# Depthwise q/k tiles from sixteen shifted copies, and both ends reordered

## What was changed

Depthwise tiles 0 and 1 get sixteen shifted copies (4 row shifts x 4 column shifts) of 8 channels each, and one matmul for each of 16 groups, into four column groups of 32. Tile 2 keeps eight copies and two passes. The number of tap loads at the start goes from 24 to 84, and the loads of statistics move behind the copies in the first steps. At the end, outputs 10 and 11 move behind the last chunk's softmax inputs; outputs 12 to 15 get buffers of their own for results, squares and residuals; VectorE takes a third of their evacuation and the last sum of squares, and ln2_w moves into its last multiplication.

```diff
+ONE_PASS = (0,1,)
+CG1 = 8
+NG1 = 16
+COMBOS1 = [(s, e) for s in range(4) for e in range(4)]
+EARLY1 = [u for u in range(16) if COMBOS1[u][0] < 3]
+LATE1 = [u for u in range(16) if COMBOS1[u][0] == 3]
+ORDERS = {
+    -3: "mean",
+    -2: "var@0 mean@1 c0 c1 c2 var@1 c3 c4",
+    -1: "c0 mean c1 c2 var@2 c3 c4",
+    0: "d0 d1 T0 d2 T1 c0 T2 c1 c2 mean gram c3 c4",
+    CH - 2: "d0 d1 T0 d2 T1 T2 gram",
+    CH - 1: "d0 d1 T0 d2 T1 T2 gram",
+    CH: "n o0@10 rk o1@10 o0@11 at o1@11 ovar@10 ovar@11",
+    CH + 1: "o0@12 o1@12 o0@13 ovar@12 o1@13 o0@14 ovar@13 o1@14 o0@15 ovar@14 o1@15 ovar@15",
+}
...
             def replicate(e, t, which):
-                for u in which:
+                if t in ONE_PASS:
+                    for u in ((EARLY1, LATE1, EARLY1 + LATE1)[which]):
+                        s, col = COMBOS1[u]
+                        at = (2 * (1 - s % 2) + 1 - col % 2) * PLANE + (s // 2) * QP + col // 2
+                        sp.dma_start(P3[t][u:128:16, :, 0:RUN - 1], Yq[t][:, e % 2, at:at + RUN - 1]).then_inc(rep_in[t], 16)
+                    return
+                for u in (EARLY, LATE, EARLY + LATE)[which]:
...
-            for d in STEPS:
+            for d in range(FIRST_STEP, CH):
                 e = d + 1
                 for t in range(NQ):
...
-                    if t == 0 and stats_of(d + 1):
+                    if t == 0 and d >= 0 and stats_of(d + 1):
                         load_stats(stats_of(d + 1))
...
+                if d < 0:
+                    load_stats(stats_of(d + 1))
...
+            load_residual(CH - 3)
+            load_residual(CH - 2)
+            store(CH - 6)
+            load_residual(CH - 1)
+            for q in range(CH - 5, CH):
+                store(q)
...
-            def depthwise(d, tok, t):
-                pe.wait_ge(rep_in[t], REP * (d + 1))
+            def depthwise(tok):
+                _, t, c = tok
+                pe.wait_ge(rep_in[t], REPS[t] * (c + 1))
...
+                if t in ONE_PASS:
+                    first = NG1 * ONE_PASS.index(t)
+                    for p in range(4):
+                        for i in range(4):
+                            g = 4 * p + i
+                            last = nc.tensor.matmul(dst[32 * i:32 * i + 32, PX * p:PX * p + PX], wdw1[:, first + g, :],
+                                                    P3[t][:, g, :].rearrange("p (a e) -> p a e", e=QP)[:, :, 0:32],
+                                                    start=True, stop=True, tile_position=(0, 32 * i))
+                    last.then_inc(dw_done, 1)
+                    return
...
+            def take_output(q):
+                dve.wait_ge(o_mm, 2 * q + 1)
+                if q == CH - 1:
+                    dve.wait_ge(fin_done, 11)
+                ob, ps = out_bufs(q)[0], slot_of(("o", 0, q))
+                nc.vector.tensor_copy(ob[:, 0], ps[:, 0:HN]).then_inc(ow_v, 1)
+                dve.wait_ge(ow_v, 2 * (q - LATE_OUT) + 1)
+                nc.vector.tensor_tensor(out_bufs(q)[1][:, 0], ob[:, 0], ps[:, 0:HN], ALU.mult).then_inc(ow_v, 1)
...
+            for stage in range(8):
+                softmax(B - 1, stage)
+            finish(CH - 6)
+            take_output(CH - 4)
+            finish(CH - 5)
+            take_output(CH - 3)
+            finish(CH - 4)
+            take_output(CH - 2)
+            finish(CH - 3)
+            take_output(CH - 1)
+            finish(CH - 2)
+            sum_out(CH - 1)
+            finish(CH - 1)
```

More of the change, by code:

```diff
@@ L41, with in_range @@
 REP = 16 * len(COMBOS)
-PAIRS = [(0, 0), (1, 0), (0, 1), (1, 1), (2, 1), (1, 2), (2, 2)]
[L43 to L63, removed]
+ONE_PASS = (0,1,)
[4 more added lines that the diff above has]
+LATE1 = [u for u in range(16) if COMBOS1[u][0] == 3]
+REPS = [16 * len(COMBOS1) if t in ONE_PASS else REP for t in range(3)]
+PAIRS = [(0, 0), (1, 0), (0, 1), (1, 1), (2, 1), (1, 2), (2, 2)]
+FIRST_STEP, LAST_STEP = -3, CH + 1
+LATE_OUT = CH - 4
+def in_range(c):
+    return 0 <= c < CH
 def soft_at(d):
@@ L93, in active @@
[L93 to L97, removed]
-def tokens(d):
-    return [t for t in FILL.get(d, SOFT if soft_at(d) else ENDING if d > CH else PLAIN) if active(d, t)]
+PLAIN = "o0 o1 d0 gm var d1 T0 gv d2 T1 c0 T2 ovar c1 c2 mean gram c3 c4"
@@ new lines @@
+SOFT = "d0 n var d1 rk T0 d2 at T1 c0 T2 o0 c1 o1 c2 ovar mean gram c3 c4"
+ORDERS = {
+    -3: "mean",
[3 rows of a table added]
+    CH - 2: "d0 d1 T0 d2 T1 T2 gram",
[3 more added lines that the diff above has]
+}
+def tokens(d):
+    found = []
+    for word in ORDERS.get(d, SOFT if soft_at(d) else PLAIN).split():
+        name, _, at = word.partition("@")
+        what, n = (name[0], int(name[1])) if name[-1].isdigit() else (name, 0)
+        usual = {"o": d - 4, "ovar": d - 4, "d": d, "T": d, "gram": d, "c": d + 2, "var": d + 2, "mean": d + 3,
+                 "gm": (d + 3) // 4, "gv": (d + 3) // 4, "n": d // 4 - 1, "rk": d // 4 - 1, "at": d // 4 - 1}[what]
+        c = int(at) if at else usual
+        if in_range(c) and (what not in ("gm", "gv") or gn_at(d)):
+            found.append((what, n, c))
+    return found
@@ L124, in build @@
         bias = sb("bias", [128, NT])
-        taps = sb("taps", [128, 24, 2, 4])
         sel16 = sb("sel16", [128, CG])
-        wdw = sb("wdw", [128, 24, 2, 64])
+        two_pass = [t for t in range(NQ) if t not in ONE_PASS]
+        wdw = sb("wdw", [128, NG * len(two_pass), 2, 64]) if two_pass else None
+        wdw1 = sb("wdw1", [128, NG1 * len(ONE_PASS), 32])
+        sel8 = sb("sel8", [128, CG1])
+        fold1 = sb("fold1", [128, 32])
         ident = sb("ident", [128, 128])
@@ L150, in build @@
         Yq = [sb(f"Yq{t}", [128, 2, 4 * PLANE]) for t in range(NQ)]
-        P3 = [sb(f"P3_{t}", [128, NG, RUN]) for t in range(NQ)]
+        P3 = [sb(f"P3_{t}", [128, NG1 if t in ONE_PASS else NG, RUN]) for t in range(NQ)]
         Yv = [sb("Yv0", [128, 2, R + 2, PW]), sb("Yv1", [128, 2, K2 + 2, PW])]
@@ L211, in build @@
         xr_in = [sem("xr_in0"), sem("xr_in1")]
+        xr_late = [sem(f"xr_late{i}") for i in range(4)]; ow_v = sem("ow_v")
         o_mm = sem("o_mm"); o_done = sem("o_done"); osum_half = sem("osum_half"); osum_done = sem("osum_done"); ovar_done = sem("ovar_done")
@@ L277, in build, with kernel_rows @@
         v_loads = [(dw_v[:, 0, :], dwv_flat[0:128, :])] + [(dw_v[half(j), 1, :], dwv_flat[128:C, :]) for j in range(2)]
-        tap_loads = [(taps[u:128:8, g0:g0 + 12, ro, cp:cp + 3], src[:, :, s - ro, :])
-                     for u, (s, cp) in enumerate(COMBOS) for ro in range(2) if 0 <= s - ro <= 2
-                     for src, g0 in ((dq, 0), (dk_v, 12))]
+        def kernel_rows(width, first, count):
+            parts = []
+            for src, g0 in ((dwq, 0), (dwk, C // width)):
+                v = src.rearrange("(g c) o a b -> c g (o a) b", c=width)
+                a, z1 = max(first, g0), min(first + count, g0 + C // width)
+                if a < z1:
+                    parts.append((a, z1, v[:, a - g0:z1 - g0]))
+            return parts
+        tap_loads = []
+        for t in range(NQ):
+            if t in ONE_PASS:
+                for a, z1, v in kernel_rows(CG1, NG1 * t, NG1):
+                    for u, (s, e) in enumerate(COMBOS1):
+                        for ro in range(2):
+                            if 0 <= s - ro <= 2:
+                                tap_loads.append((taps1[u:128:16, a:z1, ro, 3 - e:6 - e], v[:, :, s - ro, :]))
+            else:
+                for a, z1, v in kernel_rows(CG, NG * t, NG):
+                    for u, (s, cp) in enumerate(COMBOS):
+                        for ro in range(2):
+                            if 0 <= s - ro <= 2:
+                                tap_loads.append((taps[u:128:8, a:z1, ro, cp:cp + 3], v[:, :, s - ro, :]))
         @block.sync
@@ L300, in load_residual, with store @@
                     sp.wait_ge(g_done, q + 3)
+                elif q == LATE_OUT:
+                    sp.wait_ge(conv_done, NT * CH)
+                elif q < CH - 1 and q > LATE_OUT:
+                    sp.wait_ge(gram_done, CH)
+                elif q == CH - 1:
+                    sp.wait_ge(stored[0], 32 * 6)
                 else:
                     sp.wait_ge(stored[q % 2], 32 * (q // 2))
-                load_x(xr[:, q % 2], q, xr_in[q % 2])
-            def replicate(e, t, which):
-                for u in which:
+                load_x(residual(q), q, residual_in(q)[0])
+            def store(q):
+                sp.wait_ge(fin_done, q + 1)
+                for j in range(2):
+                    sp.dma_start(pixels(out_v, q, j), residual(q)[half(j)]).then_inc(stored[q % 2], 16)
+            def replicate(e, t, which):
+                if t in ONE_PASS:
[5 more added lines that the diff above has]
+                for u in (EARLY, LATE, EARLY + LATE)[which]:
                     s, cp = COMBOS[u]
@@ L357, in _ @@
             nc.gpsimd.memset(fold[:], 0.0)
+            nc.gpsimd.memset(sel8[:], 1.0)
```

(199 more changed lines are left out.)

339 lines of the change are left out of this document (172 added, 167 removed).

## The computation

```python
x_norm = layernorm_c(groupnorm(x, 32 groups), ln1_w, ln1_b)      # over the 192 channels
q = dwconv3x3(conv1x1(x_norm, wq), dwq)                          # depthwise, padding 1
k = dwconv3x3(conv1x1(x_norm, wk), dwk)
v = dwconv3x3(conv1x1(x_norm, wv), dwv)
q, k = q / norm(q, over pixels), k / norm(k, over pixels)        # per channel of a batch entry
attn = softmax(q @ k.T * scale)                                  # 8 heads of 24 x 24
out  = x + layernorm_c(attn @ v, ln2_w, ln2_b)
```

## Baseline

| what | value |
|---|---|
| median of 3 runs | 800.69 us (798.46 to 801.4) |
| the profiled execution: its own time / its span | 802.24 us / 800.5 us |
| TensorE busy | 699.7 us (87%) |
| VectorE busy | 493.6 us (62%) |
| ScalarE busy | 456.2 us (57%) |
| GpSimd busy | 139.1 us (17%) |
| the chain that ended last | PE 77%, ACT 7%, DVE 5%, issue 4%, POOL 4%, DMA 1% |
| depthwise matmuls (line 980) | 1536 records, 181.9 us busy |
| 1x1 convolution matmuls (line 966) | 768 records, 182.7 us busy |
| copies for the depthwise sums | 384 issues of 132.0 KB, 3.2 us from issue to landing |

### One profiled run, no edit

One profiled execution on the slowest core, in us unless ns is written; L12 is line 12 of the kernel. 1 busy time (PEld: TensorE's weight loads), 2 busy tenths in 40 slices (PEclk: granted clock), 3 DMA queues, 4 the chain that ended last, 5 costly groups with the idle time before them and its releaser, 6 DMA issues.

```text
span 800.5 us, 10995 instructions
## 1 busy us (share of the span) xinstructions
PE 699.7 (87%) x3994; PEld 373.2 (47%) x3994; DVE 493.6 (62%) x596; ACT 456.2 (57%) x1043; POOL 139.1 (17%) x122
## 2 busy tenths in 40 slices
PE   5747859999998989999999899999999899996781
PEld 4613235555554544645455346454545445554220
DVE  3263238576492388959593498695843787588254
ACT  1235418475766545768585835867676567555252
POOL 3000003020322110413131202122221110111131
PEclk9559869999999989999999989999999899999695
DMA  9213278547494466668677426282739234570336
GB/s 201 22 39 81 45 143 169 136 114 160 87 203 113 88 117 171 137 166 169 155 163 184 88 67 175 79 221 72 205 87 209 67 85 120 150 193 17 79 79 157
DMA packets 86300, 100.32 MB, mean 125 GB/s; under 512 B 13476, under 2 KB 63208, under 8 KB 86248
## 3 DMA queue, kind: packets, MB, share of 16 engines
q1 hardware_dynamic: 85552, 99.19, 53.8%
q10 hardware_dynamic: 696, 0.45, 0.3%
HBM read 35.11 MB, written 12.58 MB: 60 GB/s over the span
## 4 chain that ended last, share of the span: by engine, by line
PE 77%; ACT 7%; DVE 5%; issue 4%; POOL 4%; DMA 1%; ACTq 0%; POOLq 0%; DVEq 0%
PE slot L980 21%; PE slot L966 18%; PE stat L952 7%; PE gs L1005 6%; PE slot L962 6%; PE slot L993 5%; PE slot L1024 5%; PE slot L1020 5%; POOL gsum L403 2%; PE stat L946 2%; ACT z L471 1%; DMA qkT<-in_L_conv_wv_dram 1%; DVE xr L760 1%; ACT acc L561 1%; PE slot L913 1%
## 5 line engine op out<-in xcount | busy, mean ns | idle before, releaser
L980 PE MATMUL slot<-P,wdw 128*64 128x256 f32 x1536 | 181.9, 391 | 13.8 <-issue 13.8
L966 PE MATMUL slot<-z,wT 64*128 64x512 f32 x768 | 182.7, 616 | 6.3 <-DVE z L722 6.0
L748 DVE SCALAR_TENSOR_TENSOR vt<-Yv,dw_v,vt 128x1024 f32<-128x1024 f32 x128 | 171.5, 1340 | 0.0
L980 PEld LDWEIGHTS slot<-P,wdw 128*64 128x64 f32 x1536 | 109.3, 140 | 90.5 <-issue 43.6
L966 PEld LDWEIGHTS slot<-z,wT 64*128 64x128 f32 x768 | 72.3, 191 | 93.7 <-issue 85.5
L605 ACT ACTIVATE acc<-slot 128x1024 f32<-128x1024 f32 x48 | 49.2, 1026 | 113.9 <-PE slot L980 113.8
L748 DVE SCALAR_TENSOR_TENSOR vs<-Yv,dw_v,vs 128x512 f32<-128x512 f32 x128 | 110.3, 862 | 0.0
L403 POOL TENSOR_TENSOR gsum<-z 128x512 f32<-128x512 f32 x13 | 43.6, 3356 | 248.5 <-ACT z L471 248.5
L561 ACT ACTIVATE acc<-acc 128x256 f32<-128x256 f32 x192 | 77.4, 417 | 0.0
L525 ACT ACTIVATE Yq<-slot,bias 128x512 f32<-128x512 f32 x96 | 60.3, 685 | 0.0
L403 POOL TENSOR_TENSOR osq<-osq 128x512 f32<-128x512 f32 x14 | 23.9, 1704 | 206.1 <-ACT osq L577 206.1
(11 more groups left out here) (149 smaller groups left out, 747.9 us busy)
## 6 DMA issues: line engine op xcount, KB each, us to landing
P<-Yq SPq DMA_DIRECT2D x384, 132.0 KB, 3.2
xr<-in_x_dram SPq DMA_DIRECT2D x36, 384.0 KB, 6.7
out_dram<-xr SPq DMA_DIRECT2D x32, 384.0 KB, 6.8
z<-in_x_dram SPq DMA_DIRECT2D x28, 384.0 KB, 5.3
xs<-in_x_dram SPq DMA_DIRECT2D x24, 384.0 KB, 5.6
taps<-in_L_conv_dwq_dram SPq DMA_DIRECT2D x12, 2.2 KB, 2.2
taps<-in_L_conv_dwk_dram SPq DMA_DIRECT2D x12, 2.2 KB, 2.2
qkT<-in_L_conv_wq_dram ACTq DMA_DIRECT2D x1, 96.0 KB, 2.0
```

Of the source, the lines that this page charges most:

```text
L748: nc.vector.scalar_tensor_tensor(out=o, in0=src, scalar=wcol, in1=o, op0=ALU.mult, op1=ALU.add).then_inc(tap_done if n == ROUNDS else tap_ ...
L966: last = nc.tensor.matmul(dst[:, HN * j:HN * j + HN], wT[half(j), g, 128 * t:128 * t + 128], zb[half(j), g, :], start=(g == 0), stop=(g == ...
L980: last = nc.tensor.matmul(dst[64 * i:64 * i + 64, PX * p:PX * p + PX], wdw[:, NG * t + g, dd, :], P3[t][:, g, :].rearrange("p (a e) -> p a ...
```

## Timing with the edit

Slower: a run takes 36.5% more time than it did.

The changed kernel took 1094.31 us (median of 4 runs, 1087.68 to 1119.23) against 800.02 us for the kernel before (4 runs beside them, 798.46 to 801.4). The ratio is 1.3652, with a 95% interval of 1.3546 to 1.3757; it leaves out the run of 1119.23 us, which was a slow one. The profiled execution took 1089.13 us, with a span of 1087.4 us.

The account below looks back on a forecast made before the run. The prediction took TensorE to set the pace in the middle, with SyncE near its limit. It summed 800.7 - 40 (middle) - 5 (start) - 17 (end) = 738.7 us, predicting 739 us, range 710 to 780.

Parts of the forecast that it names:

- the price of the copies: Middle, SyncE's queue: at 0.60 to 0.76 us an issue, 48 issues need about 31 us of a 35.5 us chunk.
- The slower case: Middle: four column groups give nothing, 40 copies bind SyncE at some 42 us a chunk, 812 us; slower chance 0.04.
- 2.5 us a chunk, 40 us in all: Middle: gain from two depthwise tiles in four column groups, counted below the ideal 3.6 us a chunk, 58 us.
- VectorE's busy time: Middle: the faster ring will meet VectorE, busy for about 30 us of a chunk, which limits the gain.
- 5 us saved at the start: Start: without statistics loads between the copies, the 13.8 us hole before the first depthwise tile shrinks, saving 5 us.
- just ahead of the first copies: Start: 84 tap loads instead of 24 keep the queue busy until about 67 us, before the first copies.
- 17 us saved at the end: End: two outputs fill the softmax, VectorE and ScalarE share the rest in five buffers, last two chunks shorten: 17 us.

## Afterwards

### Why the prediction was wrong

**The main cause.** Of the 294 us that the changed kernel lost, 293 us go with its new copies: each of the 32 new copies a chunk goes to 8 partitions, and such a copy is carried by only 8 of the 16 DMA engines. With the same copies directed to 16 partitions, and nothing else changed, the kernel took 800.9 us instead of 1094.3 us, and each copy posted exactly eight completion records more. (The values then stand at other places than the matmuls want them: the run shows the cost and is no repair.) With full instead of ragged rows on 8 partitions it took 1086.1 us; the old kernel with two tiles' copies on 8 partitions went from 800.5 to 850.4 us.

**The step that failed: the price of the copies, "an issue costs SyncE 0.60 to 0.76 us, so 48 issues need about 31 us of a chunk".** The 40 copies were priced by SyncE's issues alone, and the time of the DMA engines that carry them was no term of the sum. The price came from copies with 16 destination partitions. In the changed kernel one of the new issues took 1.16 us on average over the run and 1.56 us in a chunk in its middle. A full queue fits this: the first seven to ten issues after a pause of SyncE's queue still took 0.60 to 0.73 us, and most of those behind them 1.0 to 2.1 us. With the copies on 16 partitions the price held (0.64 us, and 48 issues in 33 us). With them on 8, TensorE stood idle for 277.4 us waiting for these copies. How many engines carry a copy can be read in the diff (`P3[t][u:128:16]` names 8 partitions, `P3[t][u:128:8]` 16). With that spread the sum would have been: 16 rows for each engine and copy at the 73 ns that a row took before, times 32, is 37 us; 8 copies of 8 rows each make 5 us, and loads and stores 12 us (90 rows of 137 ns a chunk and engine). That is 54 us a chunk, and a chunk measured 55.3 us where it had been 38.9 us. The closeness is partly luck: with the row times of the changed kernel itself (90, 96 and 157 ns) the same sum is 66 us, as records on a full engine overlap.

**The slower case was there, with the wrong mechanism.** It said that four column groups of f32 matmuls would overlap no better than two and that the copies would then bind SyncE at 42 us a chunk, 812 us in all (42 us instead of 39.1 us in 16 chunks, less the 22 us of both ends, is 825 us and not 812 us). The column groups did overlap: a depthwise tile with one matmul for each group took 1.92 us at full clock instead of 3.60 us. The copies did bind, at 55.3 us a chunk, and by the DMA engines behind the queue.

**"2.5 us a chunk, 40 us in all" from the shorter tiles: wrong even with the copies on 16 partitions.** From the first depthwise tile to the last q-k products that kernel took 616.8 us, 8.4 us more than the one with the same ends and two passes on all tiles. An ordinary chunk took 41.4 us instead of 39.1 us. The matmul for the channel mean stands in TensorE's order ahead of the q-k products and waits for a sum on GpSimd. In these chunks that sum got through only where VectorE paused: 9.03 us instead of 4.81 us, since it starts earlier in VectorE's run and VectorE's first pause comes later. With the mean put last in the chunk, the chunk took 35.6 us and the kernel 782.7 us, 18 us less; over the middle, one pass and the move together then gained 14.7 us on the kernel with two passes, and not 40 us. The prediction feared VectorE's busy time there; the cost came from an addition on GpSimd held up beside it.

**"5 us saved at the start": wrong sign for this kernel.** With two passes on all tiles and 48 tap loads the reordered start is worth 22.7 us (87.2 us to the first depthwise tile instead of 109.9 us). With 84 it is at 114.6 us, and with the slow copies at 133.6 us. The prediction put the tap loads "just ahead of the first copies" and missed that VectorE builds the weights from them in the middle of the second chunk's layer norm, and holds up that chunk.

**"17 us saved at the end": 11.4 us measured, with two passes on all tiles.** The stretch from the last 1x1 tile to the last q-k products became 14.3 us shorter, since two outputs moved out of it, but the stretch behind it grew from 67.4 to 70.3 us, because those two outputs are made in it.

**What stays open.** The order of rows within the queue was not tried, nor was a layout in which sixteen shifted copies reach 16 partitions at the right places. No run tells what the kernel would take with both the copies on 16 partitions and the tap loads fewer, nor what the move of the mean gives with two passes, and the parts of the new start were not measured one by one.

### What to carry to other kernels

Before counting the issues of a DMA, count the partitions on its outer side: here 8 instead of 16 halved the engines that carried it, and a mean DMA share of six to eight tenths hid eight full engines beside eight that were two thirds idle. When one engine's work is made shorter, look at what the waits of other engines hang on: a sum that GpSimd makes beside a long VectorE run can end when VectorE pauses, and not when it started plus its length. And small loads that are free in bytes cost their issue, here 0.65 to 0.8 us each, in front of whatever needs them.

### What the hardware showed that was not expected

- A copy of 128 rows of about 1 KB to 8 partitions ran on 8 DMA engines (4096 completion records fewer for 512 copies) and took 1.16 us of SyncE's time on average instead of 0.64 us. The first seven to ten issues after a pause of the queue stayed at 0.60 to 0.73 us, which fits a queue that fills; its depth was not measured. A copy that TensorE waited for landed 16.7 us after its issue.
- Four 32-column groups of f32 matmuls with 256 columns overlap nearly fully: 32 records took 1.92 us, against 3.60 us in two groups of 64, both at full clock.
- One addition of 128x512 f32 on GpSimd took 1.27 us alone, and 4.81 or 9.03 us beside VectorE's tap sums, with its end 1.12 us behind the start of VectorE's next pause. In another chunk it took 1.44 us, and VectorE's operation beside it 2.29 us instead of 1.28 us.
